# Graph convolution sums turned to feature-major: the counts stream, the rows stand as weights

### Which function is being tuned?

```python
def gcn_layer(h, src, dst, norm, n, W, b):
    h = h @ W
    msg = h[src] * norm[:, None]
    agg = jax.ops.segment_sum(msg, dst, num_segments=n)
    return agg + b
...
norm = disq[src] * disq[dst]          # disq = degree ** -0.5, self loops counted
h = gcn_layer(x, src, dst, norm, n, W1, b1)
h = jax.nn.relu(h)
h = gcn_layer(h, src, dst, norm, n, W2, b2)
h = jax.nn.relu(h)
h = gcn_layer(h, src, dst, norm, n, W3, b3)
```

### What does the change do?

In the first two layers the operands of the sums change places. A tile of `hi` or `lo` (125 sources x 128 features, half of the features) is now the standing operand, and the counts of four tiles of destinations, 500 columns, move past it; the result has features on the partitions, for two halves of the features. Seven groups (six of four tiles, one of one) take the place of 25 tiles. VectorE scales a group by a row of degree roots, spread over all partitions, and ScalarE adds the bias per partition and applies Relu in place; this is already the turned operand of the next product, so the transposes are gone. The degree roots are stored to device memory word by word at the start of the stage's transfers and loaded again as a broadcast row. The ring has a ninth buffer for the last tile, and four neighbours of it form one operand. The third layer and the last convolution keep the old order of operands.

```diff
-    RING = 8
+    RING = 9
+    GROUPS = [range(t, min(t + 4, T)) for t in range(0, T, 4)]
...
-        self.ads = [k.sb(ctx, [P, N], f16) for _ in range(self.RING)]
+        self.ads = k.sb(ctx, [P, self.RING, N], f16)
+        if n > 1:
+            self.roots = k.sb(ctx, [128, N])
+            self.YT = [k.sb(ctx, [128, 2, 4 * P]) for _ in range(2)]
+            self.columns = k.sb(ctx, [128, n - 1, 2])
...
+    def slot(self, v):
+        return self.RING - 1 if v % T == T - 1 else v % T % 8
...
     def sync(self, e):
+        if self.layers > 1:
+            e.dma_start(self.k.ROOT.rearrange("(t p) -> p t", p=P), self.dis[:, :],
+                        allow_slow_non_contiguous=True).then_inc(*self.root_out.by(16))
         for n, w in enumerate(self.weights):
             e.dma_start(self.w[n][:, :, :], w.rearrange("(k p) n -> p k n", p=128)).then_inc(*self.w_in[n].by(16))
         for n, b in enumerate(self.biases):
-            e.dma_start(self.bias[n][:, :], broadcast_row(b, P)).then_inc(*self.bias_in[n].by(16))
+            e.dma_start(self.bias[n][:, :], broadcast_row(b, 128)).then_inc(*self.bias_in[n].by(16))
+        for n in range(self.layers - 1):
+            e.dma_start(self.columns[:, n, :], self.biases[n].rearrange("(h p) -> p h", p=128),
+                        allow_slow_non_contiguous=True).then_inc(
+                *self.columns_in.by(16))
         for v in range(self.layers * T):
-            if v >= self.RING:
-                e.wait_ge(*self.summed.at(v - self.RING + 1))
-            two_starts(e, self.ads[v % self.RING][:, :], self.k.ADJ16[v % T], self.ad_in[v % self.RING])
+            if v == 8 and self.layers > 1:
+                e.wait_ge(*self.root_out.at(16))
+                e.dma_start(self.roots[:, :], broadcast_row(self.k.ROOT, 128)).then_inc(*self.root_in.by(16))
+            if self.used_before(v):
+                e.wait_ge(*self.summed.at(self.sums_of(self.last_user(v))))
+            two_starts(e, self.ads[:, self.slot(v), :], self.k.ADJ16[v % T], self.ad_in[self.slot(v)])
...
-    def tensor_turn(self, e, u):
-        k, r = self.k, u - T
-        e.wait_ge(*self.finished.at(r + 1))
-        if r >= 2:
-            e.wait_ge(*self.xt_out.at(r - 1))
-        for h in range(2):
-            m = e.transpose(k.PS[:, 2 + u % 2, h * P:h * P + P], self.Y[r % 3][:, h * 128:h * 128 + 128],
-                            k.ident[0:P, 0:P])
-        m.then_inc(*self.turned.by())
...
+    def tensor_group(self, e, n, g, h, js):
+        ts = self.GROUPS[g]
+        size, first = len(ts) * P, self.slot(ts[0])
+        if js[0] == 0:
+            e.wait_ge(*self.looped.at(n * T + ts[-1] + 1))
+            if n + g > 0:
+                e.wait_ge(*self.grouped.at(14 * n + 2 * g + h - 1))
+        out = self.k.PS[:, h, 0:size].rearrange("p (t i) -> p t i", i=P)
+        for j in js:
+            if g == 0 and h == 0:
+                self.rows_there(e, n, j)
+            for x, part in enumerate((self.hi[n % 2], self.lo[n % 2])):
+                m = e.matmul(out, part[:, j, 128 * h:128 * h + 128], self.ads[:, first:first + len(ts), j * P:j * P + P],
+                             start=j == 0 and x == 0, stop=j == T - 1 and x == 1)
+        if js[-1] == T - 1:
+            m.then_inc(*self.summed.by())
...
+        for n in range(self.layers - 1):
+            late = n * T + T - 1
+            self.tensor_group(e, n, 0, 0, range(0, 8))
+            if n == 0:
+                self.tensor_size(e, 1)
+            else:
+                self.tensor_multiply(e, late)
+            self.tensor_group(e, n, 0, 0, range(8, 16))
+            if n == 0:
+                self.tensor_size(e, 2)
+            self.tensor_group(e, n, 0, 0, range(16, T))
+            self.tensor_top_turn(e, n)
+            self.tensor_group(e, n, 0, 1, range(0, 12))
+            self.tensor_top_spread(e, n)
+            self.tensor_group(e, n, 0, 1, range(12, T))
+            for g in range(1, 6):
+                u = (n + 1) * T + 4 * g - 4
+                for i, (j0, j1) in enumerate(((0, 7), (7, 12), (12, 17), (17, 22))):
+                    self.tensor_group(e, n, g, 0, range(j0, j1))
+                    self.tensor_multiply(e, u + i)
+                self.tensor_group(e, n, g, 0, range(22, T))
+                self.tensor_group(e, n, g, 1, range(0, T))
...
-    def scalar_turned(self, e, u):
...
+    def scalar_group(self, e, n, g, h):
+        size = len(self.GROUPS[g]) * P
+        e.wait_ge(*self.grouped.at(14 * n + 2 * g + h + 1))
+        if n + g + h == 0:
+            e.wait_ge(*self.columns_in.at(16 * (self.layers - 1)))
+        y = self.turned_rows(n, g)[:, h, 0:size]
+        e.activation(y, y, ACT.Relu, bias=self.columns[:, n, h:h + 1]).then_inc(*self.yt_out.by())
...
+    def vector_group(self, e, n, g, h):
...
+        e.scalar_tensor_tensor(self.turned_rows(n, g)[:, h, 0:size], self.k.PS[:, h, 0:size], self.sc[:, n, 1:2],
+                               self.roots[:, t0:t0 + size], ALU.mult, ALU.mult).then_inc(*self.grouped.by())
```

More of the change, by code:

```diff
@@ L2234, in __init__ @@
             self.rows = [k.sb(ctx, [128, 2, 2, 5, L]) for _ in range(3)]
-        self.ads = [k.sb(ctx, [P, N], f16) for _ in range(self.RING)]
+        self.ads = k.sb(ctx, [P, self.RING, N], f16)
[3 more added lines that the diff above has]
+            self.columns = k.sb(ctx, [128, n - 1, 2])
         self.w = [k.sb(ctx, [128, 2, D]) for _ in range(n)]
         self.sizes = [k.sb(ctx, [128, 2, D]) for _ in range(n)]
-        self.bias = [k.sb(ctx, [P, D]) for _ in biases]
+        self.bias = [k.sb(ctx, [128, D]) for _ in biases]
         self.Y = [k.sb(ctx, [P, D]) for _ in range(3)]
[L2240 to L2244, removed]
+        if n > 1:
+            self.XT = self.YT[0].rearrange("p h (t i) -> p (h t) i", i=P).rearrange("p (t h) i -> p t h i", h=2)
+        else:
+            self.XT = k.sb(ctx, [128, 4, 2, P])
+        self.tops, self.top, self.one, self.big = k.sb(ctx, [P, T]), k.sb(ctx, [P, 1]), k.sb(ctx, [1, 1]), k.sb(ctx, [128, 1])
+        self.eb, self.sb_ = k.sb(ctx, [128, 1], i32), k.sb(ctx, [128, 1], i32)
+        self.sc, self.most, self.shift = k.sb(ctx, [128, n, 2]), k.sb(ctx, [128, n]), k.sb(ctx, [128, n])
+        self.there, self.back = [k.sb(ctx, [P, T]) for _ in range(2)], k.sb(ctx, [P, T])
         self.id16 = k.sb(ctx, [P, P], f16)
@@ L2255, in __init__ @@
         self.w_in, self.bias_in = k.sigs("w_in", n), k.sigs("bias_in", max(1, len(biases)))
-        (self.turned, self.xt_out, self.multiplied, self.hi_out, self.topped, self.summed, self.finished,
+        (self.root_out, self.root_in, self.columns_in, self.grouped, self.yt_out) = (
+            k.sig(x) for x in ("roots_stored", "roots_loaded", "columns_in", "group_scaled", "group_out"))
+        (self.multiplied, self.hi_out, self.topped, self.summed, self.finished,
          self.top_made, self.top_turned, self.top_spread, self.scale_made, self.rest, self.vs, self.looped,
          self.id_set, self.sized, self.size_full, self.size_made) = (
-            k.sig(x) for x in ("tile_turned", "tile_xt_out", "tile_multiplied", "tile_hi_out", "tile_topped",
+            k.sig(x) for x in ("tile_multiplied", "tile_hi_out", "tile_topped",
                                "tile_summed", "tile_finished", "top_made", "top_turned", "top_spread",
@@ L2263, in __init__, with turn, sums_of, last_user @@
         self.scaled0 = k.sig("first_scaled")
+    def slot(self, v):
+        return self.RING - 1 if v % T == T - 1 else v % T % 8
+    def turn(self, v):
+        return v // T if v % T == T - 1 else 3 * (v // T) + v % T // 8
+    def sums_of(self, v):
+        n, t = v // T, v % T
+        return 14 * n + (2 * (t // 4) + 2 if n < self.layers - 1 else t + 1)
+    def last_user(self, v):
+        return max(w for w in range(v) if self.slot(w) == self.slot(v))
+    def used_before(self, v):
+        return any(self.slot(w) == self.slot(v) for w in range(v))
     def sync(self, e):
+        if self.layers > 1:
+            e.dma_start(self.k.ROOT.rearrange("(t p) -> p t", p=P), self.dis[:, :],
+                        allow_slow_non_contiguous=True).then_inc(*self.root_out.by(16))
         for n, w in enumerate(self.weights):
@@ L2280, in gpsimd @@
             for v in range(self.layers * T):
-                own = self.ads[v % self.RING][:, (v % T) * P:(v % T) * P + P]
-                e.wait_ge(*self.ad_in[v % self.RING].at(32 * (v // self.RING + 1)))
+                own = self.ads[:, self.slot(v), (v % T) * P:(v % T) * P + P]
+                e.wait_ge(*self.ad_in[self.slot(v)].at(32 * (self.turn(v) + 1)))
                 e.tensor_tensor(own, own, self.id16[:, :], ALU.add).then_inc(*self.looped.by())
@@ L2329, in tensor_multiply_pair @@
         m.then_inc(*self.multiplied0.by())
-    def tensor_turn(self, e, u):
-        k, r = self.k, u - T
-        e.wait_ge(*self.finished.at(r + 1))
-        if r >= 2:
-            e.wait_ge(*self.xt_out.at(r - 1))
-        for h in range(2):
```

(154 more changed lines are left out.)

### What does the profiler show before the change?

One profiled execution on the slowest core, in us unless ns is written; L12 is line 12 of the kernel. 1 busy time (PEld: TensorE's weight loads), 2 busy tenths in 40 slices (PEclk: granted clock), 3 DMA queues, 4 the chain that ended last, 5 costly groups with the idle time before them and its releaser, 6 DMA issues. The chain is left out here.

```text
span 4310.5 us, 66626 instructions
## 1 busy us (share of the span) xinstructions
PE 3481.1 (81%) x23646; PEld 3058.0 (71%) x23646; DVE 2688.3 (62%) x6857; ACT 1610.6 (37%) x4210; POOL 1295.2 (30%) x1348
## 2 busy tenths in 40 slices
PE   4677774845777785998899999799997799959695
PEld 3555653644555664785788888799997799949695
DVE  6899996565888857884788888742124333353544
ACT  2344542213444444552566666621101232220131
POOL 6777761736777720000000000000000222200263
PEclk8778886977887887999999999999999899979898
DMA  5455542344555555320000000144444311163424
GB/s 158 135 151 155 144 142 96 97 106 135 145 150 153 144 153 147 93 61 15 1 1 1 1 1 1 43 108 117 124 132 165 99 38 38 33 144 104 147 72 128
DMA packets 196680, 418.11 MB, mean 97 GB/s; under 512 B 54965, under 2 KB 127803, under 8 KB 195984
## 3 DMA queue, kind: packets, MB, share of 16 engines
q1 hardware_dynamic: 135440, 250.10, 20.5%
q0 software_dynamic: 60928, 164.04, 13.4%
HBM read 329.64 MB, written 84.35 MB: 96 GB/s over the span
## 5 line engine op out<-in xcount | busy, mean ns | idle before, releaser
L833 POOL DMA_INDIRECT sb<-features,sb x850 | 839.9, 988 | 262.2 <-issue 258.4
L2002 PE MATMUL ps<-sb 128*128 128x125 f32 x5184 | 635.6, 279 | 71.0 <-DVE sb L2066 69.9
L2002 PEld LDWEIGHTS ps<-sb 128*128 128x128 f32 x5184 | 595.0, 192 | 111.6 <-DVE sb L2066 110.3
L2377 PE MATMUL ps<-sb 125*125 125x256 f16 x5000 | 563.4, 273 | 0.0
L2377 PEld LDWEIGHTS ps<-sb 125*125 125x125 f16 x5000 | 550.0, 137 | 5.7
L3310 ACT ACTIVATE sb<-ps,sb 128x128 f32<-128x128 f32 x784 | 220.4, 375 | 543.2 <-PE ps L3236 543.2
L2033 ACT ACTIVATE sb<-ps 128x125 f32<-128x125 f32 x1296 | 330.0, 273 | 223.5 <-PE ps L2002 194.7
L1156 PE MATMUL ps<-sb 128*125 128x260 f32 x1700 | 388.6, 388 | 14.3 <-PEq L1154 13.9
L1156 PEld LDWEIGHTS ps<-sb 128*125 128x125 f32 x1700 | 320.5, 190 | 96.6 <-issue 44.3
L3236 PE MATMUL ps<-sb 128*128 128x128 f32 x3136 | 382.1, 277 | 1.8 <-DVE sb L3277 1.8
L3236 PEld LDWEIGHTS ps<-sb 128*128 128x128 f32 x3136 | 368.2, 194 | 2.3 <-DVE sb L3277 2.1
(11 more groups left out here) (354 smaller groups left out, 5017.6 us busy)
## 6 DMA issues: line engine op xcount, KB each, us to landing
sb<-adj SPq DMA_DIRECT2D x125, 683.6 KB
neg<-sb SPq DMA_DIRECT2D x25, 683.6 KB
adj<-sb SPq DMA_DIRECT2D x25, 683.6 KB
sb<-neg SPq DMA_DIRECT2D x25, 683.6 KB
sb<-rows_y SPq DMA_DIRECT2D x30, 560.0 KB
sb<-in_L_ffn_W SPq DMA_DIRECT2D x16, 1024.0 KB
sb<-features,sb POOLq DMA_INDIRECT x850, 2.8
sb<-adj SPq DMA_DIRECT2D x125, 79.3 KB
```

Source lines behind the costliest of these rows:

```text
L833: e.indirect_dma_start(hgs[i % 4][:, w, :], None, k.HR, indirect(ids[i % 3][:, w:w + 1])).then_inc(*hg_in[i % 4].by(16))
L2002: return e.matmul(sums(n, g)[:, 0, :], V[:, y, (4, 0, 5, 1, 2, 3)[g], :], self.old_h(n)[:, y, :], start=False, stop=y == 1, skip_group_che ...
L2377: m = e.matmul(self.k.PS[0:P, v % 2, 0:D], self.ads[v % self.RING][:, j * P:j * P + P], part[:, j, :], start=j == 0 and x == 0, stop=j == ...
```

### How fast was the old version?

| | before |
|---|---|
| time, median of 3 runs | 4309.56 us (4307.41 to 4311.69) |
| profiled execution, time | 4312.44 us |
| profiled execution, span | 4310.5 us |
| TensorE busy, share of the span | 81% |
| VectorE, ScalarE, GpSimd busy | 62%, 37%, 30% |
| front of the convolutions, about | 2779 to 2831 us |
| sums of the three layers, first to last | 2831 to about 3298 us |

### What was expected?

The prediction took TensorE to bound the kernel where the change acts. From 4309.6 us it took 12 us off for the sums, added 19 us for the store and wrote 4316 us, 8 times in 10 between 4296 and 4339.

### Faster or slower?

The edit hardly moved the run time (-0.2%).

| | before | after |
|---|---|---|
| time, median | 4309.49 us (4305.35 to 4313.06, 20 runs) | 4300.27 us (4295.81 to 4307.95, 20 runs) |
| ratio to before, 95% interval | | 0.998 (0.9973 to 0.9986) |
| profiled execution: time, span | 4312.44 us, 4310.5 us | 4301.91 us, 4296.7 us |
| TensorE matmul records in the program | 23,646 | 22,446 |

The change gains 9.2 us. So parts of the stage are compared, not spans.

A forecast was written before the change was run, and what follows sets the result against it.

The forecast's parts named there:

- TensorE bounds the stage before and after: Three layers of the stage: TensorE is busy for all of every 50 us slice, so it bounds the kernel there.
- A turn pair is worth 0.2 us, 10 us in all: First two layers: by columns two transposes per tile take 0.2 us; dropping them on 50 tiles removes 10 us.
- Fewer columns give 6 us at 0.42 ns a column: Sums of the first two layers: 312,500 columns per layer in place of 320,000 remove 6 us in both layers.
- First and last group give back 4 us: First two layers: the short last group and the first group, waiting for the rows' maximum, may give back 4 us.
- The store of 3125 words holds up the weights and with them the front: Stage start: single words are stored ahead of the weights, which had no slack; ScalarE, then TensorE and VectorE stop.
- It costs 19 us, all of it on the path: Degree-root store at the stage's start: taken as 19 us, with no idle stretch before the first sums to hide it.
- The rival that the store takes over 30 us: Degree-root store: 125 rows run on five engines, estimated 44 us; over 30 us was given one chance in five.
- The way to the other side: Stage start: words cost little in a queue, weights come only 3 us late, time about 4300 us; no separate chance.

### Why was the prediction wrong?

The measured outcome is 9.2 us faster (0.998, 0.9973 to 0.9986), against a forecast of 4316 us. The time lies within the range of 4296 to 4339 us, but on the other side of no change. The main cause: TensorE, which bounds the first two layers, has less to do. Dropping the turns (two transposes per tile) is worth 10.2 us there: with them put back the two layers took 323.99 instead of 313.81 us, and the kernel 4311.7 us. Moving 312,500 instead of 320,000 columns per layer is worth up to 7.2 us: with the columns put back the layers took 321.03 us, and the kernel 4307.69 us. Together that is 17.4 us; 15.9 us arrived. Of the rest, 1.3 us is that a sum of 512 columns took longer (219.5 ns) than two sums of 256 before the change (218.4 ns), and 0.3 us that TensorE stopped for 1.07 instead of 0.76 us around the search for the maximum of the rows. The front took 6.1 us back. The new store of single words made it 4.4 us longer when it was put alone into the kernel before; 1.8 us, near the rest of it, stand in two weight products that ran at the lower clock (granted 0.50).

- *TensorE bounds the stage before and after.* Right: it was busy for all of the 50 us slices in both.
- *A turn pair is worth 0.2 us, 10 us in all.* Right: 0.21 us by the starts before, 10.2 us put back.
- *Fewer columns give 6 us at 0.42 ns a column.* Right: the sums of the two layers went from 273.0 to 267.4 us, 5.6 us less with the loss of the short groups in it.
- *First and last group give back 4 us.* Too much: about 0.8 us. The 200 sums of 125 columns took 56 ns each where 125 columns at 0.427 ns are 53.4 ns, 0.5 us in all, and the stop for the maximum grew by 0.3 us. With that the layers lost 15.9 us, not 12.
- *The store of 3125 words holds up the weights and with them the front.* The mechanism was right: the store alone, in the kernel before, made it 4.75 us slower, with a wait of ScalarE for the weights of 5.7 us.
- *It costs 19 us, all of it on the path.* This is the step that failed, and the sign of the forecast with it. The words went by in some 7 us, the wait for the weights was 5.34 us, and the front grew by 4.4 us with the store alone and by 6.1 us in the changed kernel. The price of a word was taken from packets of 1.2 KB, 70 ns of one engine, as an upper bound, and the estimate then went above even the 14 us that this bound gives over 16 engines. By the same reckoning a word took about 17 ns. A packet of 1.2 KB carries 300 times the bytes of a word; a bound that far away should have been weighted down, not up. With 6 in place of 19, the same sum gives 4309.6 - 12 + 6 = 4304 us (with 19 it is 4316.6, where 4316 was written).
- *The rival that the store takes over 30 us*, given one chance in five, rested on five engines for 125 rows by the Trainium skill (DMA: Bandwidth & Descriptors, "Why a DMA increments its semaphore by 16 and not by 1") at 70 ns a word. The trace does not bear it out: the words were through after some 7 us. On the number of engines the runs agree in direction only: the store cut into 112 and 13 rows moved at 5 to 6 GB/s instead of 2.
- *The way to the other side*, words that cost little and a time of about 4300 us, is what came. That its time was met is in part luck: the front lost twice the 3 us that it had for it, and the layers gave 4 us more.

With the store issued behind the weights the kernel took 4297.61 us: the wait went, 3.05 us of the front came back, and the front still was 3.1 us longer than before the change, 2.5 us of it in two weight products that ran at the lower clock. Why the clock falls where it does in the front is not settled. That the store is on the path is shown; that all of the front's 6.1 us could be had back is not.

### What carries over to other kernels?

Where one engine bounds a stage, count what it streams, not how many instructions it issues: half as many matmuls bought nothing at 0.427 ns a column either way, while the turns and the saved columns were worth what the starts of the matmuls showed. A small transfer put first in a queue is paid for by whatever stands behind it, so a store that nobody needs soon goes behind the loads that the stage begins with. The price of a tiny packet is not read from one 300 times its size; if the decision hangs on it, such a bound is the top of a wide range, not its middle.

### What did the runs show of the hardware?

- Of 3125 separate words stored by one transfer, 2837 went by in 6.0 us at 2 GB/s, 17 ns of packet time each; cut into 112 and 13 rows they went at 5 to 6 GB/s.
- After the split store the weights came at 49 to 91 GB/s for five microseconds, and the wait for them did not shrink (6.18 us, 5.34 us behind the unsplit store). The cause is open.
- Counts of four tiles, moved with a stride between the tiles, took 0.427 ns a column, as plain rows of 256 did. From 500 to 512 columns the step was 6.0 ns, 0.50 ns a column.
- In a front with short stops TensorE's granted clock moves between its two levels, and the same eight records take 1.89 or 3.62 us. Through two such products the changed kernel's front lost 1.8 us, and 2.5 us with the store behind the weights.
